# A five-stage transformer block: norms, clears and key loads moved between stages, more banks and buffers

### Which function is being tuned?

```python
def reference(x, ctx_1024, fside_BxSx2_0, mask_BxS2_bf1, ...weights...):
    x = x + cross_attention_rope(_layernorm(x), ctx_1024, fside)   # 32 heads of 8
    x = x + L0_ffn(_layernorm(x), ...)
    x = x + masked_cross_attention(_layernorm(x), ctx_1024, mask)  # 16 heads of 128
    x = x + top8_mixture(_layernorm(x), ...)                       # 32 experts of 96
    return x

def L0_ffn(x, ln_w, ff_ln_w, wq, wk, wv, wo, wg, w1, w3, w2):
    h = rms(x, ln_w)
    q, k, v = h @ wq, h @ wk, h @ wv                # 32 heads of 64, 8 of keys
    q, k = rope(q, k)
    scores = where(tril, q @ k.T / 8, -1e30)
    x = x + (softmax(scores) @ v) @ wo
    h = rms(x, ff_ln_w)
    gate = softmax(top_k(h @ wg, 4))                # 16 experts of 256
    return x + sum_e(gate_e * (silu(h @ w1[e]) * (h @ w3[e])) @ w2[e])
```

### What was edited?

- First stage: the statistics of the norm come ahead of the rotary turn of the first keys. The clearing of a_kz and of a_nmax and the first five loads of a_kz move from the attention's block to the projections' block.
- First attention: its loop on VectorE and GpSimd also makes both norms of the causal attention's first batch up to the factor of the second.
- Causal attention: only that second result is left at its head. The key and value projections wait for hT alone, the first eight projections go to banks of their own, the first four rotary turns alternate between two pairs of product tiles, and the query weights' remainders are all made before the loop on GpSimd. The loop also norms the first three batches for the top-4 mixture, in place.
- Masked cross attention: its loop also norms the first three batches for the top-8 mixture. Two small loads wait for its folded weights.
- Both mixtures norm only the last batch at their heads.
- Top-8 mixture: three e_gated buffers in place of two.

The diff, with one line of context (lists of semaphores, some tile declarations, and renamed arguments left out):

```diff
@@ -297,6 +299,9 @@
         a.v = a.sb("a_v", [P, TILES, DIM])
+        a.nmax = a.sb("a_nmax", [P, A_NSLOTS, TPB, P], F32R)
+        a.kz = a.sb("a_kz", [P, A_KSLOTS, A_GROUP, SEQ], F32R)
+        a.s_nzero, a.s_kzero = a.sem("a_nzero"), a.sem("a_kzero")
@@ -431,9 +436,6 @@
             def _(dve):
-                dve.wait_ge(m.s_a_weights, 64)
-                dve.wait_ge(m.s_rot, 1)
@@ -450,10 +452,12 @@
+                dve.wait_ge(m.s_x, 16)
+                layernorm_variance(dve, ln, lambda i: m.x[:, i, :], 0)
+                dve.wait_ge(m.s_rot, 1)
                 dve.wait_ge(s_kv_ps, 1)
                 rotate(0, 0)
-                dve.wait_ge(m.s_x, 16)
-                vector_layernorm(dve, ln, lambda i: m.x[:, i, :], lambda i: h[:, i, :], 0)
+                layernorm_result(dve, ln, lambda i: m.x[:, i, :], lambda i: h[:, i, :], 0)
@@ -462,17 +466,37 @@
+            @block.sync
+            def _(sp):
+                sp.wait_ge(a.s_kzero, 1)
+                sp.wait_ge(s_rT, FILLS)
+                for n in range(A_KSLOTS):
+                    load_key_blocks(sp, m, a, n)
...
                 gpsimd_rstd(pool, ln, m, 0)
+                pool.wait_ge(ln.done, TILES)
+                pool.memset(a.kz[:].bitcast(F32), 0.0).then_inc(a.s_kzero, 1)
+                pool.memset(a.nmax[:].bitcast(F32), 0.0).then_inc(a.s_nzero, 1)
...
                                            stacked[:, n, :, 0, :].bitcast(F32), ALU.subtract).then_inc(s_rest, 1)
+def load_key_blocks(sp, m, a, n):
+    b, g = divmod(n, A_GROUPS)
+    for c in range(A_GROUP):
+        at = slice(c * A_STACK, (c + 1) * A_STACK)
+        sp.dma_start(a.kz[at, n % A_KSLOTS, c, :].bitcast(F32), a.kT[at, g, b * SEQ:(b + 1) * SEQ].bitcast(F32))\
+            .then_inc(m.s_a_kz[n % A_KSLOTS], 16)
@@ -484,13 +508,12 @@
     WIDE = TPB * SEQ
-    PSLOTS, QSLOTS, NSLOTS, KSLOTS = 8, 3, 3, A_KSLOTS
+    PSLOTS, QSLOTS, NSLOTS, KSLOTS = 8, 3, A_NSLOTS, A_KSLOTS
     MAXROW = 3 * A_HD
     with ExitStack() as stack:
         t = Memory(nc, stack)
-        nmax = t.sb("a_nmax", [P, NSLOTS, TPB, P], F32R)
+        nmax, kz = a.nmax, a.kz
         qm = t.sb("a_qm", [P, QSLOTS, SEQ], F32R)
-        kz = t.sb("a_kz", [P, KSLOTS, A_GROUP, SEQ], F32R)
@@ -512,23 +535,25 @@
+        def first_x(i):
+            return m.x[:, i, :]
+        def first_h0(i):
+            return m.x[:, TILES + i, :]
...
-        s_kzero = t.sem("a_kzero")
         with nc.Block() as block:
             @block.sync
             def _(sp):
-                sp.wait_ge(s_kzero, 1)
-                for n in range(GROUPS):
-                    b, g = divmod(n, A_GROUPS)
-                    if n >= KSLOTS:
-                        sp.wait_ge(s_score, A_GROUP * (n - KSLOTS + 1))
-                    for c in range(A_GROUP):
-                        at = slice(c * A_STACK, (c + 1) * A_STACK)
-                        sp.dma_start(kz[at, n % KSLOTS, c, :].bitcast(F32), a.kT[at, g, b * SEQ:(b + 1) * SEQ].bitcast(F32)).then_inc(s_kz[n % KSLOTS], 16)
+                for n in range(KSLOTS, GROUPS):
+                    sp.wait_ge(s_score, A_GROUP * (n - KSLOTS + 1))
+                    load_key_blocks(sp, m, a, n)
...
@@ -676,6 +700,14 @@
                             finish(b)
+                    if finishing(s, 18) == 0:
+                        dve.wait_ge(s_x, 1)
+                        layernorm_variance(dve, m.b_ln, first_x, 0)
+                    if finishing(s, 22) == 0:
+                        layernorm_result(dve, m.b_ln, first_x, first_h0, 0)
+                    if finishing(s, 26) == 0:
+                        dve.wait_ge(m.b_ln.done, TPB)
+                        rmsnorm_square(dve, m.b_rms, first_h0, 0)
@@ -707,16 +739,17 @@
             def _(pool):
-                pool.memset(nmax[:].bitcast(F32), 0.0).then_inc(s_zero, 1)
                 pool.memset(vaug[:], 0.0).then_inc(s_zero, 1)
-                pool.memset(kz[:].bitcast(F32), 0.0).then_inc(s_kzero, 1)
-                pool.wait_ge(s_zero, 2)
+                pool.wait_ge(s_zero, 1)
                 for j in range(2):
                     ones = vaug[:, :, :, :, :].rearrange("p s t (g j c) e -> p (s t g) j c e", j=2, c=A_GROUP)
                     last = pool.memset(ones[:, :, j, :, j * 2 * A_HD + A_HD], 1.0)
                 last.then_inc(s_zero, 1)
-                pool.wait_ge(s_zero, 3)
+                pool.wait_ge(s_zero, 2)
                 for b in range(BATCH):
+                    if b == BATCH - 1:
+                        gpsimd_rstd(pool, m.b_ln, m, 0)
+                        gpsimd_rstd(pool, m.b_rms, m, 0)
@@ -746,8 +779,11 @@
     AT_Q, AT_QT = (-12, -10), (-5, -3)
-    AT_HT, AT_K, AT_KT, AT_V = -17, (-16, -14), (-9, -7), (-8, -6)
+    AT_HT, AT_K, AT_KT, AT_V = -18, (-16, -14), (-9, -7), (-8, -6)
     FIRST, END = AT_HT, UNITS + AT_ADD
+    AT_NEXT = (AT_ADD + 34, AT_ADD + 38)
+    START_BANKS = (5, 0, 1, 2, 3, 4, 5, 7)
+    START_ROPES = 4
...
@@ -817,16 +853,30 @@
         zero_bf = t.sb("b_zero_bf", [P, P], BF16)
...
             return lambda i: a[:, b * TPB + i, :]
+        def normal(b):
+            return m.x[:, TILES:, :] if b == 0 else hn[:, :, :]
+        def projected(at):
+            return ps[:, START_BANKS[at] if at < len(START_BANKS) else PROJ, :]
+        def products_of(r):
+            if r < START_ROPES and r % 2:
+                return prob[:, 4:6, :, :].rearrange("p s a n -> p s (a n)")
+            return mul[:, :, :]
@@ -854,11 +904,14 @@
                     b, c = (n, 0) if what != "q" else divmod(n, CHUNKS)
-                    pe.wait_ge(s_side_rest, side("h", b, 0))
+                    if what == "q":
+                        pe.wait_ge(s_side_rest, side("h", b, 0))
+                    else:
+                        pe.wait_ge(s_hT, b + 1)
                     if what == "q" and b == 0:
                         pe.wait_ge(s_wq_rest, c + 1)
-                    if at:
-                        last = projections[at - 1]
+                    if at == 6 or at >= len(START_BANKS):
+                        last = projections[0 if at == 6 else 6 if at == len(START_BANKS) else at - 1]
@@ -866,10 +919,10 @@
                         if what == "q":
-                            mm = split_matmul(pe, ps[:, PROJ, :], [hT_parts[:, r, k, of_tile] for r in range(2)],
+                            mm = split_matmul(pe, projected(at), [hT_parts[:, r, k, of_tile] for r in range(2)],
                                               [wq[:, c, r, k, :] for r in range(2)], k == 0, k == KD - 1)
                         else:
-                            mm = pe.matmul(ps[:, PROJ, :], hT[:, k, of_tile], {"k": m.wk, "v": m.wv}[what][:, k, :],
+                            mm = pe.matmul(projected(at), hT[:, k, of_tile], {"k": m.wk, "v": m.wv}[what][:, k, :],
@@ -913,6 +966,8 @@
                         pe.wait_ge(s_probT_late if i else s_probT, j)
+                    elif u == 1:
+                        pe.wait_ge(s_v, 1)
@@ -986,19 +1041,20 @@
                 def h0_normalised(b):
-                    rmsnorm_result(dve, rms, lambda i: hn[:, i, :], lambda i: hr[:, i, :], b)
-                    dve.tensor_copy(h0[:, b * TPB:(b + 1) * TPB, :], hn[:, :, :]).then_inc(s_h0, 1)
+                    rmsnorm_result(dve, rms, lambda i: normal(b)[:, i, :], lambda i: hr[:, i, :], b)
+                    if b:
+                        dve.tensor_copy(h0[:, b * TPB:(b + 1) * TPB, :], hn[:, :, :]).then_inc(s_h0, 1)
...
                     dve.wait_ge(s_proj, projections.index((what, n, i)) + 1)
-                    if r:
-                        dve.wait_ge(s_r, r)
-                    src = ps[:, PROJ, :].rearrange("p (h d) -> p h d", d=B_HD)
+                    if r >= 2:
+                        dve.wait_ge(s_r, r if r > START_ROPES else r - 1)
+                    src = projected(projections.index((what, n, i))).rearrange("p (h d) -> p h d", d=B_HD)
                     cos, sin = (const(m, s)[:, i * B_HD:(i + 1) * B_HD].unsqueeze(1).to_broadcast([P, HEADS_CHUNK, B_HD])
                                 for s in ("cos", "sin"))
-                    by_cos, by_sin = (mul[:, a, :].rearrange("p (h d) -> p h d", d=B_HD) for a in range(2))
+                    by_cos, by_sin = (products_of(r)[:, a, :].rearrange("p (h d) -> p h d", d=B_HD) for a in range(2))
@@ -1008,7 +1064,10 @@
                     dve.wait_ge(s_projected, B_PAIRS * (b + 1))
-                    dve.wait_ge(s_h0, b + 1)
+                    if b:
+                        dve.wait_ge(s_h0, b)
+                    else:
+                        dve.wait_ge(s_h0_first, 1)
@@ -1028,8 +1087,7 @@
-                for part in (h0_variance, h0_result, h0_square, h0_normalised):
-                    part(0)
+                h0_normalised(0)
@@ -1060,6 +1118,12 @@
                             part(b)
+                    b = batch_at(s, AT_NEXT[0])
+                    if b is not None:
+                        rmsnorm_square(dve, m.c_rms, row(h0, b), b)
```

(77 more changed lines are left out.)

### What did one profiled run look like?

How to read it: one execution, slowest core, us unless ns; L and a number is a source line. 1 busy time by engine, 2 the same in 40 slices (tenths; PEclk the granted TensorE clock), 3 DMA queues, 4 the chain that set the end, 5 groups by cost and what they waited for, 6 DMA issues and landing times. The chain is left out here.

```text
span 1429.2 us, 22649 instructions
## 1 busy us (share of the span) xinstructions
PE 1277.6 (89%) x8184; PEld 1022.5 (72%) x8184; DVE 714.3 (50%) x1562; ACT 659.1 (46%) x1667; POOL 522.0 (37%) x499
## 2 busy tenths in 40 slices
PE   4679993689999999968999999988999997999997
PEld 3556661457766667647888888877989986778885
DVE  4356655454655645436333333385555555733335
ACT  2646661245545545543344343355555552343432
POOL 1320003344434434323455555313222231355544
PEclk8979996999999999997999999999999997999999
DMA  6011101000000000014111111000000001243422
GB/s 225 1 38 33 32 20 45 1 1 2 1 1 1 2 1 1 2 55 138 45 44 44 44 46 42 1 20 1 1 1 2 1 1 56 81 122 104 120 83 89
DMA packets 43326, 55.21 MB, mean 39 GB/s; under 512 B 6592, under 2 KB 36032, under 8 KB 42976
## 3 DMA queue, kind: packets, MB, share of 16 engines
q1 hardware_dynamic: 43232, 53.97, 12.6%
HBM read 48.58 MB, written 1.18 MB: 35 GB/s over the span
## 5 line engine op out<-in xcount | busy, mean ns | idle before, releaser
L103 PE MATMUL ps<-c_hT,c_w_parts 128*128 128x512 f32 x768 | 182.5, 394 | 0.6 <-DVEq L1366 0.6
L103 PEld LDWEIGHTS ps<-c_hT,c_w_parts 128*128 128x128 f32 x768 | 144.0, 190 | 29.4 <-issue 0.7
L103 PE MATMUL ps<-e_hT,e_up 128*128 128x512 f32 x576 | 140.8, 397 | 0.1
L1774 POOL TENSOR_TENSOR d_prob<-d_prob,d_inv 128x512 f32<-128x512 f32 x64 | 66.7, 1042 | 174.4 <-DVE d_inv L1736 174.1
L1422 POOL TENSOR_TENSOR c_act<-c_hidden,c_act 128x512 fp32r<-128x512 f32 x64 | 81.6, 1297 | 132.1 <-ACT c_act L1323 132.1
L103 PEld LDWEIGHTS ps<-e_hT,e_up 128*128 128x128 f32 x576 | 109.7, 191 | 25.2 <-DVE e_hidden L2013 0.6
L1160 POOL TENSOR_TENSOR b_prob<-b_prob,b_inv 128x256 f32<-128x256 f32 (+1 forms) x128 | 103.2, 827 | 58.3 <-DVE b_inv L1037 58.3
L672 DVE TENSOR_REDUCE a_nmax<-ps 128x2 fp32r<-128x512 f32 x128 | 81.9, 686 | 59.7 <-PE ps L558 59.4
L1107 ACT ACTIVATE b_prob<-ps,b_nmax 128x128 f32<-128x128 f32 (+1 forms) x256 | 105.3, 423 | 12.5 <-DVE b_nmax L1042 11.5
L1096 ACT ACTIVATE b_probT<-ps 128x512 f32<-128x512 f32 x64 | 38.2, 598 | 156.3 <-PE ps L918 156.3
L1660 ACT ACTIVATE d_prob<-ps,d_nmax 128x256 f32<-128x256 f32 x128 | 59.6, 471 | 95.8 <-DVE d_nmax L1732 95.8
(11 more groups left out here) (322 smaller groups left out, 2901.6 us busy)
## 6 DMA issues: line engine op xcount, KB each, us to landing
c_w<-in_L_ffn_w SPq DMA_DIRECT2D x48, 256.0 KB, 3.2
e_raw<-in_e_blocks SPq DMA_DIRECT2D x24, 384.0 KB, 3.3
e_spread<-e_weights SPq DMA_DIRECT2D x16, 384.0 KB, 4.3
a_kz<-a_kT SPq DMA_DIRECT2D x128, 32.0 KB, 1.8
e_spread<-e_weights SPq DMA_DIRECT2D x16, 256.0 KB, 4.2
wq<-in_L_ffn_wq SPq DMA_DIRECT2D x1, 2048.0 KB, 11.9
wo<-in_L_ffn_wo SPq DMA_DIRECT2D x1, 2048.0 KB, 17.3
wq<-in_L_xattn_Wq SPq DMA_DIRECT2D x1, 2048.0 KB, 11.3
```

The source lines that it names most:

```text
L103: mm = pe.matmul(out, lhsT[a], rhs[b], start=start and n == 0, stop=stop and n == len(terms) - 1)
L1774: pool.tensor_tensor(p, p, inv[:, u, :].unsqueeze(2).to_broadcast([P, GQ, SEQ]), ALU.mult).then_inc(s_prob, 1)
```

### How long did it take before?

| | |
|---|---|
| time before, median of 3 runs | 1437.51 us (1431.13 to 1439.19) |
| profiled execution, its own time | 1430.94 us |
| span of the profile | 1429.2 us |
| TensorE matmul, share of the span | 1277.6 us, 89% |
| TensorE weight load | 1022.5 us, 72% |
| VectorE | 714.3 us, 50% |
| ScalarE | 659.1 us, 46% |
| GpSimd | 522.0 us, 37% |
| mean granted clock of TensorE | 0.954 of full speed |

### What was expected?

TensorE, busy 89% of the span, was taken to bound the kernel, waiting almost only at seams between stages. Savings of 52 us less 4 us for inserted norms gave 48 us: 1437.5 to about 1389 us, range 1371 to 1407 us.

### Faster or slower?

Faster: a run takes 4.0% less time than it did.

The changed kernel takes 1377.53 us (median of 4 runs, 1375.66 to 1379.45) beside 1435.8 us for the kernel before (median of 4 runs): a ratio of 0.9596, 95% interval 0.9564 to 0.9629. Its profiled execution took 1378.11 us, with a span of 1376.3 us against 1429.2 us, and a mean granted clock of TensorE of 0.973 against 0.954. The profiled execution of the kernel before, 1430.94 us, lay 4.9 us under its median, so the two traces show 52.9 us of the 58.3 us between the medians.

The account below looks back on a forecast made before the run.

Parts of the forecast that it names:

- First stage: At the start of the first stage, TensorE's 8.8 us wait for the normalised input was to halve, saving 4.4 us.
- Key blocks: Before the first attention, TensorE's 13.5 us wait for key blocks was to move under the projections, saving 13 us.
- Causal head: At the causal attention's entrance, a wait of some 4 for 14.3 us and a 7 us shorter chain: first scores 17 us sooner.
- GpSimd's four remainders and additions: At the causal attention's entrance, GpSimd's remainders and four rope additions were to become the chain, shorter by 7 us.
- Third buffer: The third weighted buffer was to take half of 7.4 us of waits for GpSimd, 3.7 us.
- Top-4 head: Before the top-4 mixture, one batch of four left to norm: three quarters of the waits go, 8.2 of 10.9 us.
- Top-8 head: Before the top-8 mixture, one batch of four left to norm: three quarters of the waits go, 5.6 of 7.5 us.
- The charge for the inserted norms: Three norms each in the causal and cross attention loops, where VectorE's reductions gate the next scores: 4 us lost.
- The strongest way to the other side: Inserted norms stall TensorE several us per batch, its clock drops, later stages lose the gain: near 1447 us; slower given 0.02.

### Why the prediction came out as it did

The main cause of the gain of 52.9 us in the profile (58.3 us between the medians, 1435.8 to 1377.5 us) is that TensorE stands still for less time: 103.3 us in place of 151.6 us, while it is busy for nearly as long (1277.6 and 1273.0 us). Most of that lies where one stage hands over to the next; the stretches at these places became 43.3 us shorter. Undone one at a time in the new kernel, the clearing and first loads of the key blocks cost 16.0 us of the span, the earlier turn of the causal attention's rows (their transposes one step sooner) 12.8 us, and the banks and product tiles 9.9 us. The forecast of 48 us named the hand-overs, but not the turn of the rows, most of which acts inside a loop. Step by step:

- **First stage, 4.4 us forecast: 5.4 us in the traces.** The statistics run ahead of the key rotation. This part was not tried by itself.
- **Key blocks, 13 us forecast: 12.4 us in the traces.** With the clearing and the first loads put back alone, the first key scores came 13.0 us later, and the kernel took 1393.5 us.
- **Causal head, 17 us forecast (10 off the wait for the normalised rows, 7 off the chain behind it): 17.4 us up to the first reciprocal.** Of that 11.0 us lie before the first transposes, where the norm of the first batch no longer stands (not tried by itself). Behind them lies the chain of projections: 22.0 us from the first transposes to the first scores, in place of 28.8 us. With one bank and one pair of product tiles again, the first scores came 11.4 us later, at 241.3 us, in part because TensorE's clock stayed at 0.50 until 226 us. The forecast held GpSimd's four remainders and additions for the chain left over, and that step was wrong. They end at 224.1 us of the new trace, 5.8 us ahead of the first scores, and TensorE itself is the chain: from its first key projection to the first scores it is busy for 17.4 of 17.6 us, the first 5 us with a granted clock of 0.50 to 0.52. The row of that stretch (from and to, length, then busy time and instructions of PE, PEld, VectorE, ScalarE and GpSimd, granted clock, DMA share, GB/s):

```profile
212.30:229.93 17.63, 17.39 (x58) 9.77 (x58) 10.55 (x20) 4.06 (x8) 12.03 (x8) 0.85 0.09 29
```

- **Third buffer, 3.7 us forecast: 3.3 us in its stretch,** and the waits for GpSimd fell from 7.4 to 2.9 us. Not tried by itself.
- **Top-4 head, 8.2 us forecast: 1.7 us. This term was mis-sized, for two reasons.** The rule that one batch of four is left, so that three quarters of the wait go, forgets what does not shrink with the tiles: entering the block (2.0 us of TensorE's waits in the new trace), nine small steps, the power, and a result pass whose first tiles run beside GpSimd in both kernels: it took 5.20 us for eight tiles and takes 2.62 us for two, half and not a quarter. The norms put back cost 4.7 us at the head, so that is their worth. The other 3.0 us went to TensorE's clock: from the first router matmul to the first up projection 7.6 us passed in the new kernel, with a granted clock of 0.50 (1.2 GHz) nearly throughout, and 4.6 us before, mostly at 2.4 GHz. The clock is not tied to the norms: with them put back it stayed at 1.2 GHz too.
- **Top-8 head, 5.6 us forecast: 6.4 us in the traces,** and 6.2 us with the norms put back.
- **The charge for the inserted norms, 4 us in both loops: mis-sized in the cross attention, and in the causal loop hidden by a gain that the forecast did not see.** In the cross attention the loop became 5.7 us longer. The norms put back made it 5.5 us shorter, the head 6.2 us longer, and the kernel took 1376.7 us, the same. So for the top-8 mixture the move took from one place what it gave at the other. In the causal loop the norms cost about 1.5 us: with them put back at the mixture's head it took 341.5 us in place of 343.0 us.
- **Missing from the sum: the earlier turn of the rows, over 12 us.** Two small edits of the causal attention have no term of their own: the rows of each batch are transposed one step earlier, and the key projection waits for hT, not for its remainder too. In the kernel before, TensorE stood still for 11.4 us in four such waits, one for each batch, 9.0 us of them in the loop, and behind such a wait it ran slower for a while: at one batch the four matmuls of the projection took 3.46 us at a granted clock of 0.50 to 0.61, where the new kernel needs 1.98 us at 1.00. The edits alone on the kernel before made it 12.6 us shorter in the profile (ratio 0.9879, 0.9846 to 0.9911), and undone in the new kernel they cost 12.8 us. The row with the 11.4 us stood in the list of TensorE's waits, fourth from the top, and the forecast passed over it, holding that the waits lie almost all where one stage hands over to the next. Which of the two edits brings how much was not tried.

So the forecast's total, 48 us against 52.9 us in the traces, came near by luck, because two errors of opposite sign met: 6.5 us too much at the top-4 head, and 4 us of loss forecast for the two loops, which together came out 3.5 us shorter. How one such insertion costs TensorE time is seen on VectorE's timeline in the cross attention's loop of the new kernel:

```profile
998.36 0.68 DVE L1830 TENSOR_TENSOR d_q_or_o_rest<-ps,d_q_or_o 128x512 fp32r<-128x512 f32 x1
998.96 0.74 DVE L233 BATCH_NORM_STATS2 e_ln_st<-x 128x6 f32<-128x256 f32 x2
...
1000.49 0.68 DVE L1809 TENSOR_REDUCE d_nmax<-ps 128x2 f32<-128x512 f32 x1
```

The statistics and their small steps fill 1.5 us between two steps of the loop, and the next maximum, on which the softmax hangs, comes behind them. TensorE's waits for the remainders that VectorE makes for this attention (d_q_or_o_rest) came to 13.3 us with the norms and 8.1 us without. That the delay shown here is the one that reaches TensorE is argued from the order of the rows; the loop's length with and without the norms is measured.

The strongest way to the other side, in which every inserted norm stalls TensorE by several us, was real but small: 5.7 us for three batches in the cross attention and 1.5 us in the causal loop.

### What carries over to other kernels?

Price a wait by its total over a loop, not only by its longest single case: four waits of at most 3.0 us, one for each batch, were worth 12.6 us, nearly as much as the single wait of 13.5 us for the key blocks. Moving a norm from a seam into a loop has a price in the loop, and an engine's share of busy time does not tell it: VectorE was busy for 54% of the causal loop and 57% of the cross attention's without the norms, the norms added 8.4 and 5.7 us of work to it, and the loops became 1.5 and 5.5 us longer. So the move gave 3.2 us at one mixture (4.7 less 1.5) and nothing at the other. Which step of a loop the insertion delays is the likely reason, and was not shown. When work at a seam shrinks by a share of its tiles, take the share of the pass over the tiles alone, and leave the fixed steps around it in the sum.

### What did the runs show of the hardware?

The result pass over two tiles at the top-4 head took 2.62 us, and the same instruction on two tiles of the same size at the causal head 0.58 us. New kernel's timeline:

```profile
207.22 0.58 DVE L279 TENSOR_SCALAR b_hr<-x,b_rms_small 128x256 f32<-128x256 f32 x2
```

```profile
592.47 3.81 POOL L1486 TENSOR_TENSOR c_w_parts<-c_w,c_w_parts 128x512 fp32r<-128x512 f32 x3
592.54 2.62 DVE L279 TENSOR_SCALAR inner<-inner,c_rms_small 128x256 f32<-128x256 f32 x2 [0.82 <-POOL c_rms_small L291]
```

At the causal head GpSimd starts only at 208.85 us; at the top-4 head it works beside VectorE all the time. The kernel before shows the same pass at the causal head with GpSimd at work beside it, and there it took 4.77 us:

```profile
233.37 7.04 POOL L1146 TENSOR_TENSOR b_wq_parts<-wq,b_wq_parts 128x1024 fp32r<-128x1024 f32 x3
233.43 4.77 DVE L277 TENSOR_SCALAR b_hr<-b_hn,b_rms_r 128x256 f32<-128x256 f32 x2 [0.81 <-POOL b_rms_r L289]
```

The Trainium skill's page "Advanced Engine Details and Errata" (VectorE Performance Modes, Mode Summary) states that VectorE's second port to SBUF is shared with GpSimd, so that GpSimd's instructions and VectorE's two-port ones hold each other up. The trace agrees in that the pass is short where GpSimd stands still and long where it works; that the pass uses the second port is not shown here.

TensorE's clock came back at different speeds after the same work. In the kernel before, and in the one with the top-4 norms put back, TensorE stood still for 10.45 us at this head and then ran the same transposes and router matmuls. The first had a clock of 0.92 in the 4 us from 648 us, which begin 3.9 us after the first transposes; the second still had 0.50 in the 4 us from 600 us, which begin 3.6 us after them, and through the rest of the router. The slower course was no single case: from the first router matmul to the first up projection 7.6 us passed in the trace of the new kernel and in all five traces with a part of it undone, and 4.6 us in the trace of the kernel before and in the one with the turn of the rows alone. What decides between the two is open; it made 3.0 us here.
